# Two halves of a value job, a swapped pair of projections and a new order of the last step in a fused transformer kernel

### Which function is being tuned?

```python
# first block
q_in = x @ Wq + _lora(x, q_down, q_up, q_alpha)
org_ctx = context[:, :end, :]
ipa_ctx = context[:, end:, :]                 # the 4 extra keys
k_in = org_ctx @ Wk + _lora(org_ctx, k_down, k_up, k_alpha)
v_in = org_ctx @ Wv + _lora(org_ctx, v_down, v_up, v_alpha)
out = _attention(q_in, k_in, v_in)            # 16 heads of 64
ipa_k = ipa_ctx @ Wk_ipa
ipa_v = ipa_ctx @ Wv_ipa
out_ipa = _attention(q_in, ipa_k, ipa_v)
out = out + IPA_SCALE * out_ipa
return out @ Wo + bo + _lora(out, o_down, o_up, o_alpha)
...
# fourth block, node c of 6
q = ew[c, 0] * (nodes[in_q] @ We[eq] + be[eq])
k = ew[c, 1] * (nodes[in_k] @ We[ek] + be[ek])
v = ew[c, 2] * (nodes[in_v] @ We[ev] + be[ev])
o = _mha(q, k, v, Wq[c], Wk[c], Wv[c], Wo[c])  # 8 heads of 16
nodes[c] = act_w[c] * o + q
...
out = nodes[NUM_NOD - 1]
return _layernorm(out, ln_g, ln_b)
```

### What does the change do?

Pair 5's queries (`q:5`) trade places with its keys (`k:5`): they are projected behind unit 14 and the keys behind unit 15. The extra keys' value job moves from unit 20 to unit 21, and its first four pairs are projected at the end of unit 20, into the same bank. In the last step of the last block the first value product stands ahead of the fourth unit's transposes, VectorE's first copy stands ahead of the fourth row maximum, and the addition that makes `x2` stands behind `widen`.

```diff
-           11: "q:4", 12: "v:1", 13: "v:3 v:7", 14: "k:5", 15: "q:5", 17: "k:6 q:6", 20: "v:5 iv:0", 22: "k:7",
+           11: "q:4", 12: "v:1", 13: "v:3 v:7", 14: "q:5", 15: "k:5", 17: "k:6 q:6", 20: "v:5", 21: "iv:0", 22: "k:7",
...
-            def ipa_project(bank):
+            def ipa_project(bank, pairs):
 
                 pe.wait_ge(Z["in_iv"], 16)
-                for j in range(PAIRS):
+                for j in pairs:
                     last = mm(bank[:, IPA * j:IPA * j + IPA], wvi[:, 128 * j:128 * j + 128], ctxT[:, SM:S], start=True, stop=True)
...
-                    last = ipa_project(bank)
+                    last = ipa_project(bank, range(PAIRS // 2, PAIRS))
...
                 for f in jobs_at(w):
                     job(f)
+                if ("iv", 0) in jobs_at(w + 1):
+                    m = JOB["iv", 0]
+                    pe.wait_ge(*released([f for f in JOBS[:m] if job_bank(JOB[f]) == job_bank(m)][-1]))
+                    ipa_project(ps[:, job_bank(m), :], range(PAIRS // 2))
...
             turn(STEPS - 1, 2)
+            r_values(STEPS - 1, 0)
             turn(STEPS - 1, 3)
-            r_values(STEPS - 1, 0)
             inverses(STEPS - 1)
             r_values(STEPS - 1, 1)
             output(STEPS - 1)
...
+                if i == STEPS - 1:
+                    copy_even(i, 0)
                 r_row_max(i, 3)
-                copy_even(i, 0)
                 if i + 1 < STEPS:
+                    copy_even(i, 0)
                     q_stack(i + 1)
-                else:
-
-                    v.tensor_tensor(x2[:, :, :], xs[:, :, :], gb[:, 1, :].unsqueeze(1).broadcast_to((128, TT, D)), ALU.add)
...
             widen(STEPS - 1)
+            link(v.tensor_tensor(x2[:, :, :], xs[:, :, :], gb[:, 1, :].unsqueeze(1).broadcast_to((128, TT, D)), ALU.add))
             last_scaled(0)
```

### Where does the old version spend its time?

The page is one execution under the profiler, slowest core; times in us unless marked ns, Lnnn a source line. Parts: engine busy times, 40 slices in busy tenths (PEclk is TensorE's granted clock), DMA queues, the critical chain, the costliest instruction groups (busy, mean ns, idle before and its releaser), DMA issues.

```text
span 269.6 us, 6064 instructions; the slowest of 8 cores (266.6 to 269.6 us)
## 1 busy us (share of the span) xinstructions
PE 248.7 (92%) x2101; PEld 194.0 (72%) x2101; DVE 198.7 (74%) x492; ACT 177.9 (66%) x507; POOL 107.2 (40%) x184
## 2 busy tenths in 40 slices
PE   2899999999999998999999989998999989898983
PEld 1376655665667575899997867987888878797862
DVE  3577889768667648986658776787787877888774
ACT  2055776767463616578949565778787889887770
POOL 4189934342202195996010000383063443617001
PEclk9999999999889999999999999999999999999998
DMA  6993000000027099700000000000000000000000
GB/s 143 227 318 86 4 1 0 2 0 4 0 75 239 15 318 311 262 2 0 2 1 0 2 0 4 2 0 2 0 4 4 0 2 1 2 1 2 2 1 22
DMA packets 2670, 13.93 MB, mean 52 GB/s; under 512 B 464, under 2 KB 816, under 8 KB 2224
## 3 DMA queue, kind: packets, MB, share of 16 engines
q1 hardware_dynamic: 2640, 13.54, 17.3%
HBM read 13.41 MB, written 0.13 MB: 50 GB/s over the span
## 4 chain that ended last, share of the span: by engine, by line
PE 68%; DVE 13%; ACT 7%; issue 5%; DMA 3%; POOL 1%; SPq 1%; POOLq 0%; DVEq 0%
PE ps L957 10%; PE ps L973 8%; PE ps L744 7%; PE ps L998 6%; PE ps L727 5%; PE ps L716 5%; DMA w_kvc<-in_kc 3%; PE ps L767 3%; PE ps L858 3%; ACT pq L1326 3%; DVE r_nm L1709 2%; PE ps L839 2%; DVE w L1715 2%; DVE k_st L1468 2%; PE ps L755 1%
## 5 line engine op out<-in xcount | busy, mean ns | idle before, releaser
L1326 ACT ACTIVATE pq<-ps,r_nm 128x256 f32<-128x256 f32 (+1 forms) x112 | 55.9, 514 | 4.6 <-DVE r_nm L1709 3.3
L1709 DVE TENSOR_REDUCE r_nm<-ps 128x2 f32<-128x512 f32 (+1 forms) x64 | 43.7, 686 | 9.4 <-PE ps L957 9.2
L957 PE MATMUL ps<-kpad,parts 128*128 128x256 f32 (+1 forms) x224 | 45.6, 321 | 0.2 <-issue 0.2
L973 PE MATMUL ps<-cst,pq 128*128 128x128 f32 x256 | 39.3, 276 | 6.2 <-DVE w L1715 4.9
L1210 ACT ACTIVATE pq<-ps,nm 128x508 f32<-128x508 f32 x32 | 21.9, 686 | 26.8 <-DVE nm L1529 26.8
L973 PEld LDWEIGHTS ps<-cst,pq 128*128 128x128 f32 x256 | 29.0, 141 | 11.8 <-ACT pq L1326 5.7
L957 PEld LDWEIGHTS ps<-kpad,parts 128*128 128x128 f32 x224 | 30.7, 189 | 3.1 <-issue 2.8
L554 POOL TENSOR_SCALAR kpad<-k_hi 32x256 fp32r<-32x256 f32 x40 | 16.3, 408 | 35.3 <-ACT k_hi L1353 32.5
L1332 ACT COPY w<-ps 128x512 f32<-128x512 f32 x32 | 18.9, 590 | 11.7 <-PE ps L973 11.1
L1326 ACT ACTIVATION_READ_ACCUMULATOR pq<-ps,r_nm 128x1 f32 x112 | 23.6, 211 | 0.0
L1715 DVE COPY w<-ps 128x512 f32<-128x512 f32 x32 | 21.9, 684 | 2.2 <-PE ps L973 2.2
(11 more groups left out here) (250 smaller groups left out, 543.6 us busy)
## 6 DMA issues: line engine op xcount, KB each, us to landing
raw<-in_raw SPq DMA_DIRECT2D x1, 3840.0 KB, 22.3
w<-in_w1T SPq DMA_DIRECT2D x1, 2048.0 KB, 9.7
w<-in_w2T SPq DMA_DIRECT2D x1, 2048.0 KB, 9.7
probs<-in_up SPq DMA_DIRECT2D x2, 512.0 KB, 11.6
w_kvc<-in_kc SPq DMA_DIRECT2D x1, 576.0 KB, 9.2
w_qo<-in_w_qo SPq DMA_DIRECT2D x1, 512.0 KB, 14.4
cst<-in_cst SPq DMA_DIRECT2D x1, 449.0 KB, 6.8
w_kvc<-in_w_kv SPq DMA_DIRECT2D x1, 384.0 KB, 11.9
```

The lines of the kernel that those rows point to most:

```text
L957: last = mm(ps[:, score_bank(i, u), nk * n:nk * n + nk], qs[:, g, 128 * t:128 * t + 128], all_keys(r, part, 4 * g + j), start=(part == 0), ...
L973: last = pe.transpose(ps[:, 2 + u % 2, 128 * n:128 * n + 128], pq[:, at % 4, 128 * n:128 * n + 128], ident)
L1326: last = a.activation(pq[:, place % 4, nk * n:nk * n + nk], ps[:, score_bank(i, u), nk * n:nk * n + nk], ACT.Exp, bias=r_nm[:, t, h:h + 1] ...
L1709: v.tensor_reduce(r_nm[:, t, 4 * g + at[0]:4 * g + at[-1] + 1], ps[:, score_bank(i, u), :].rearrange("p (n k) -> p n k", n=len(at)), AX.X, ...
```

### How long did it take before?

| | before |
|---|---|
| time, median of 3 runs (lowest to highest) | 273.91 us (272.05 to 275.4) |
| time of the profiled execution | 271.42 us |
| its span, slowest core (0) | 269.6 us |
| spans of cores 0 to 7 | 269.6, 269.0, 267.7, 267.5, 268.2, 266.9, 268.5, 266.6 us |
| granted clock of cores 0 to 7, mean | 0.989, 0.989, 0.996, 0.994, 1.000, 0.995, 1.000, 0.999 |
| TensorE busy | 248.7 us (92%) |
| VectorE, ScalarE, GpSimd busy | 198.7 (74%), 177.9 (66%), 107.2 us (40%) |
| the chain that ended last, share by engine | PE 68%, DVE 13%, ACT 7%, issue 5%, DMA 3%, POOL 1% |

### Did it help?

The kernel now needs 0.73% less time.

| | before | after |
|---|---|---|
| time, median of 20 runs each | 272.64 us | 270.76 us |
| ratio after to before, 95% interval | | 0.9927 [0.9905, 0.9949] |
| profiled execution | 271.42 us | 269.7 us |
| its span, slowest core | 269.6 us (core 0) | 267.9 us (core 5) |
| spans of cores 0 to 7 | 269.6, 269.0, 267.7, 267.5, 268.2, 266.9, 268.5, 266.6 us | 266.2, 267.7, 265.7, 267.2, 266.5, 267.9, 265.7, 267.9 us |

What follows compares the result with a forecast made beforehand. The matrix engine was taken to bound the first attention stage, and a cross-engine chain of transposes, copies and value products the end. Gains 1.0 + 0.5 + 0.4 = 1.9 us gave 272.0 us from 273.91, range 270.3 to 273.8.

Steps and rivals of the forecast that it cites:

- the three places: Extra keys' value job (clock, 1.0 us), pair 5's queries before its scores (0.5 us), kernel's end (0.4 us).
- 0.5 us for the swap: Pair 5's scores waited 0.66 us for GpSimd's query copy; 0.5 us counted, since later keys could take up the rest.
- The clock term: Behind the extra keys' value job: two separated halves mostly avoid the clock's fall (1.6 us lost); slowest core gains about 1.0 us.
- The end term: Last step: first value half ahead of the last transposes lets the second start earlier; at most 0.6 us, 0.4 us counted.
- the moved addition: At the kernel's end: the addition was said not to be on the path that sets the time.
- The way to a slower time: Each half brings its own clock fall (1.6 us at most), later keys delay scores 0.7 us more; 275.8 us.

### Why the prediction came out near the time, and which of its terms were wrong

The prediction was 272.0 us from 273.91, a gain of 1.9 us; the time fell by 1.9 us between the medians and 2.0 us by the ratio (0.9927 [0.9905, 0.9949]). Both times lie 1.2 to 1.3 us under the predicted pair, because it started from a median of 3 runs and the median of 20 is 272.64 us. The prediction named the three places rightly, but its terms, 1.0 us for the clock, 0.5 us for the swap and 0.4 us for the end, were mis-sized in both directions. That the sum came so near the measured gain is in part luck: errors of opposite sign offset each other, and the parts measured one by one do not reach 2.0 us.

Below, the span of a core is its time in one execution, and the mean span is its mean over the eight cores and over the executions compared. The value job is the projection of the extra keys' values for all eight pairs of heads.

**The main cause is the swap of pair 5's projections.** The scores of pair 5 waited for the last of GpSimd's copies of the queries. With the queries projected first, the stretch from unit 16's first score matmul to unit 20's takes 9.33 us in place of 10.25 us, 0.92 us less on every core; with the swap alone the mean span fell by 0.91 ± 0.22 us. The prediction counted 0.5 of an idle time of 0.66 us. Two steps failed. It took the idle time shown for the whole price of the wait, but matmuls that need not wait overlap with the shown end of the one before (0.25 us in the trace of after), so the wait cost 0.90 us. And it held back a part because the keys, now later, might take up the gain; they were ready 1.54 us ahead of the scores, since keys do not pass through GpSimd.

**The clock term was mis-sized the other way.** The prediction read a fall to half clock behind the value job on the slowest core of one profile, and counted the distance to the next undisturbed core, 1.0 us, as gained each time. That the fall would go away was right as far as the profiles show: with the job in halves none of 24 profiled cores fell, with it whole in its old place six of 32, and a fall costs 1.5 us. But whether the halving does this is not shown apart from the move to the next unit: with the job whole, one unit later, none of 8 cores fell either. And a fall lengthens the time only where it meets the core that ends last. The profile of before, with three of eight cores fallen, showed more than the three other profiles with the job in the old place, where one of eight fell. With the halves alone the mean span fell by 0.34 ± 0.15 us, and no gain in time showed (1.0012 [0.9979, 1.0044]); taking only the halves out of the changed kernel cost 0.27 ± 0.15 us of mean span. In the mean span the term should have been the price times the share of cores that fall, 1.5 x 6/32 = 0.3 us. For the slowest core an estimate from the four profiles with the job in its old place is 0.65 us: without the falls the slowest core would have ended 1.1 us earlier in one, 1.5 us in another and no earlier in two, where a core that had not fallen ended last. The changed kernel with and without the halves differed by 0.6 us in the mean time (270.62 and 271.21 us, standard error 0.4 us).

**The end term was too large by 0.15 us.** At most 0.6 us was to be had, the distance between the end of ScalarE's last copy and the value products that read it, and 0.4 us was counted. Measured were 0.25 us on every core, with the end changed alone as with all three parts. Of the rest, 0.20 us went to the copy itself, which now comes that much later: the first value half stands ahead of the transposes that the copy reads. And 0.14 us of the distance stayed. The term overlooked that what is moved forward on a busy engine pushes back what it passes. That the moved addition is not on the path was right, as far as the trace of after shows: VectorE makes it from 261.29 to 261.71, while TensorE runs the last transposes (261.14 to 261.80).

**The way to a slower time did not come.** It wanted a fall behind each half and late keys. No fall was seen in three profiled executions with the halves, and with the queries first no core of four profiled executions had its scores held up: the stretch to unit 20 took 9.33 to 9.34 us on all 32.

The parts measured one by one sum to 0.92 + 0.25 + 0.3 = 1.4 to 1.5 us of mean span, and in a later comparison all three together gave 1.44 ± 0.12 us of it, with a ratio of 0.9958 [0.9932, 0.9985], 1.1 us of time. The 2.0 us of the first comparison lie above that; the two intervals meet between 0.9932 and 0.9949. Whether the difference is more than chance in which core ends last is open.

### What carries over to other kernels?

Price a wait on a pipelined engine by the distance between the starts of the same two instructions with and without it, not by the idle time shown, and project first what has the longest way to its reader. A loss that strikes some cores in some executions is worth its price times how often it strikes in the mean of the cores, and in the time only what it adds to the core that ends last; it needs several profiles before it is worth a term. When a product is moved ahead of a transpose on the same engine, subtract what the transpose's reader loses.

### What did the runs show of the hardware that was not expected?

A granted clock of half speed (0.50 for 2.95 us on the slowest core of before) came behind sixteen matmuls of four columns each, with TensorE shown as busy throughout, and it came on some cores and not on others of the same execution: three, one, one and one of eight in four profiles with the job in its old place. The Trainium skill (TensorE: Matmul & The Clock Gate, section What's actually happening) says that the activity window behind the clock gate runs freely and does not start anew with the kernel, so that the same kernel meets it differently from run to run. The spread over cores agrees with that, and the runs do not show whether it is the reason.

A fall strikes the feed-forward stage too, where TensorE is also shown as busy throughout. With the swap alone, core 4 by stretch (start and end, then the busy time of TensorE, its weight loads, VectorE, ScalarE and GpSimd, the granted clock, the DMA share and GB/s):

```profile
115.00:120.00 5.00, 5.00 (x46) 5.00 (x45) 3.50 (x8) 3.88 (x12) 4.90 (x7) 1.00 0.01 3
120.00:130.00 10.00, 10.00 (x81) 10.00 (x80) 6.27 (x14) 9.10 (x21) 3.54 (x7) 0.87 0.00 0
130.00:137.00 7.00, 7.00 (x55) 7.00 (x54) 4.37 (x12) 3.30 (x6) 0.00 (x0) 0.81 0.01 2
```

From the first matmul of its first projection to that of the bias rows behind it the stage took 34.0 to 34.6 us on the four cores of that die (4 to 7), where an undisturbed core needs 32.8 us: 1.2 to 1.8 us, nearly as much as the whole change gains, and no part of the change touches it.

And the start alone can decide which core is the slowest. In a second profile of the changed kernel core 4 had the half clock in its first projections and core 7 not (busy time by stretch, each under the header of its core):

```profile
core 4 of [0, 1, 2, 3, 4, 5, 6, 7], span 269.6 us
...
15.00:20.00 5.00, 5.00 (x14) 3.50 (x13) 2.07 (x3) 2.57 (x5) 4.75 (x6) 0.52 1.05 302
...
core 7 of [0, 1, 2, 3, 4, 5, 6, 7], span 265.6 us
...
15.00:20.00 5.00, 4.65 (x32) 3.98 (x33) 4.78 (x10) 2.65 (x6) 4.83 (x6) 1.00 1.03 331
```

Core 4's first scores came at 20.14 us and core 7's at 16.31 us, and the two cores ended 269.6 - 265.6 = 4.0 us apart: nearly all of the difference was there before the first score. The half clock can be only a part of it: core 4 began its first key projection 13.03 - 11.50 = 1.53 us later than core 7, after waits, and needed 2.30 us more from there to its first scores.
